# Decoder layer on one core: the order of next-sequence values, the projection, partial tiles, weight splits and the last feed-forward

**Profiler page.** The page is one execution under the profiler, slowest core; times in us unless marked ns, Lnnn a source line. Parts: engine busy times, 40 slices in busy tenths (PEclk is TensorE's granted clock), DMA queues, the critical chain, the costliest instruction groups (busy, mean ns, idle before and its releaser), DMA issues.

```text
span 2219.5 us, 54614 instructions
## 1 busy us (share of the span) xinstructions
PE 2122.1 (96%) x18572; PEld 1867.9 (84%) x18572; DVE 1483.1 (67%) x4548; ACT 1128.9 (51%) x2568; POOL 691.3 (31%) x847
## 2 busy tenths in 40 slices
PE   7998789999999999999999999999999999999998
PEld 6888678888888888888888888888888888888887
DVE  5454467677766766776777767666777777677664
ACT  5544455555555554555545555545555455555452
POOL 2000223333333333333333333333333333333331
PEclk9999899999999999999999999999999999999999
DMA  8997532233323333322333233333223332333310
GB/s 258 289 290 216 147 73 64 63 67 72 69 51 75 76 76 76 76 64 63 64 72 74 50 71 76 76 76 76 66 64 62 70 76 50 69 76 76 76 44 10
DMA packets 180580, 196.58 MB, mean 89 GB/s; under 512 B 50130, under 2 KB 135154, under 8 KB 180466
## 3 DMA queue, kind: packets, MB, share of 16 engines
q1 hardware_dynamic: 180532, 195.94, 38.2%
HBM read 69.37 MB, written 58.87 MB: 58 GB/s over the span
## 4 chain that ended last, share of the span: by engine, by line
PE 82%; ACT 7%; DVE 5%; issue 3%; DMA 2%; POOL 1%; SPq 1%; ACTq 0%; POOLq 0%; DVEq 0%
PE ps L1190 13%; PE ps L1372 11%; PE ps L1230 9%; PE ps L1231 9%; PE ps L1338 5%; PE ps L1266 5%; PE ps L1199 4%; PE ps L1213 3%; ACT probs L649 3%; PE ps L1281 3%; PE ps L1255 3%; PE ps L1171 3%; PE ps L1356 3%; PE ps L1140 2%; PE ps L1154 2%
## 5 line engine op out<-in xcount | busy, mean ns | idle before, releaser
L1230 PE MATMUL ps<-r_h,w 128*128 128x256 f16 x2048 | 461.9, 273 | 1.1 <-DVE r_l L838 1.1
L1231 PE MATMUL ps<-r_l,w 128*128 128x256 f16 x2048 | 460.6, 273 | 0.0
L852 DVE CUSTOM_DVE_ANT_0 junk<-ps,causal 128x128 bf16<-128x128 f32 (+1 forms) x1024 | 330.8, 356 | 132.1 <-PE ps L1255 122.0
L498 POOL TENSOR_SCALAR_AFFINE_SELECT probs<-probs 128x512 f32<-128x512 f32 x256 | 163.4, 638 | 471.4 <-ACT probs L649 467.7
L624 ACT ACTIVATE p2r<-ps,low 128x77 f32<-128x77 f32 x1024 | 242.2, 338 | 43.9 <-DVE low L891 43.2
L512 POOL TENSOR_TENSOR p<-p2r,inv 128x308 f32<-128x308 f32 x256 | 200.5, 783 | 198.0 <-DVE inv L902 193.7
L1372 PE MATMUL ps<-vo_h,p2t 128*128 128x256 f32 (+1 forms) x1280 | 239.4, 290 | 8.0 <-DVE p2t L909 8.0
L1230 PEld LDWEIGHTS ps<-r_h,w 128*128 128x128 f16 x2048 | 200.0, 98 | 35.0 <-issue 9.5
L587 ACT ACTIVATE r_h<-ps 128x512 f16<-128x512 f32 x256 | 148.8, 597 | 155.7 <-PE ps L1231 139.6
L522 POOL TENSOR_SCALAR var_eps<-mv 128x2 f32<-128x2 f32 x96 | 21.0, 219 | 655.2 <-DVE mv L827 655.2
L838 DVE SCALAR_TENSOR_TENSOR r_l<-ps,r_h 128x512 f16<-128x512 f32 x256 | 172.4, 684 | 76.5 <-ACT r_h L587 76.5
(11 more groups left out here) (145 smaller groups left out, 4797.1 us busy)
## 6 DMA issues: line engine op xcount, KB each, us to landing
vo_scratch<-vo_out SPq DMA_DIRECT2D x80, 448.0 KB, 4.4
vo<-vo_scratch SPq DMA_DIRECT2D x64, 512.0 KB
q_st<-p2t SPq DMA_DIRECT2D x192, 128.0 KB
k_bd<-p2t SPq DMA_DIRECT2D x192, 128.0 KB, 6.5
q<-q SPq DMA_DIRECT2D x128, 128.0 KB, 2.1
k_bd<-k_scratch SPq DMA_DIRECT2D x64, 154.0 KB, 3.5
x_in<-in_x SPq DMA_DIRECT2D x32, 256.0 KB, 2.7
out<-y SPq DMA_DIRECT2D x32, 256.0 KB, 6.4
```

The costliest lines, as they stand in the source:

```text
L852: dve.tensor_tensor_reduce(out=junk[:, e, b * P:b * P + width], in0=ps[:, bank + b, e * width:(e + 1) * width], in1=causal[:, (1 - b) * P: ...
L1230: pe.matmul(dst, w1[:, kk, m * P:(m + 1) * P], r0_h[:, kk, :], start=kk == 0, stop=False)
L1231: last = pe.matmul(dst, w1[:, kk, m * P:(m + 1) * P], r0_l[:, kk, :], start=False, stop=kk == KF - 1)
```

**Old kernel.**

| what | value |
|---|---|
| median of 3 runs (lowest to highest) | 2223.31 us (2220.95 to 2224.39) |
| the profiled execution's own time | 2221.23 us |
| its span | 2219.5 us |
| TensorE matmul busy | 2122.1 us (96%) |
| VectorE busy | 1483.1 us (67%) |
| ScalarE busy | 1128.9 us (51%) |
| GpSimd busy | 691.3 us (31%) |
| TensorE in the chain that ended last | 82% |
| mean granted TensorE clock | 0.992 |

**Task.**

```python
x = _layernorm(x + self_attention(x, w_qkv, b_qkv, w_proj, b_proj))      # 16 heads of 16
x = _layernorm(x + cross_attention(x, ctx, ctx, w_q, w_k, w_v, w_o))     # 16 heads of 64
h = s0 * ([x, -x] @ sign(k0)); h = relu(h) * 2                           # 512 -> 1024
h = s1 * (h @ sign(k1));       h = relu(h) * 2                           # 1024 -> 1024
h = s2 * (h @ sign(k2))                                                  # 1024 -> 256
return _layernorm(x + h)
```

**Modification.**

- In each stage of TensorE's list `self_values(i + 1)` moves from ahead of the projection to behind it; `Z_PJ` goes from 8 to 11, so that 11 instead of 8 pieces of `layer1` stand ahead of the projection and 6 instead of 9 behind it.
- On ScalarE `transposed_x(i + 1)` moves ahead of `self_probs(i, 3)`.
- Cross-attention's five tiles of transposed probabilities are taken as (4), (0, 1), (2, 3) instead of (0, 1), (2, 3), (4); tile 4 is the partial one. The third transposition moves ahead of the first output product in both groups.
- The splits of the later weights run in four chunks in slots 4 to 7 of groups 0 and 1 instead of at the group's end; the binary weights run in slots of groups 2 and 3.
- The first sequence's scores start two slots later, and its pairs 6 and 7 move into its stage.
- The added epsilon of the layer norm moves from GpSimd to VectorE.
- At the end the transposition of the last sequence uses bank 3 and stands between the two halves of `layer2(B - 2)`; the last `layer0` uses four banks and drops its wait for a bank, and the last `layer2` interleaves its halves.

```diff
@@ split weights
-        def split_pieces(job, part):
+        def split_chunks(job, part):
             if job == 3:
-                return qkv_pieces((wqkv_h, wqkv_l)[part]) + [(stage_p, (wp_h, wp_l)[part][:])]
-            return [(stage_q, (wq_h, wq_l)[part][:])]
+                pieces = qkv_pieces((wqkv_h, wqkv_l)[part]) + [(stage_p, (wp_h, wp_l)[part][:])]
+                return pieces[0:1], pieces[1:5], pieces[5:9], pieces[9:]
+            dst = (wq_h, wq_l)[part]
+            return [[(stage_q[:, c // 2, c % 2 * 512:(c % 2 + 1) * 512], dst[:, c // 2, c % 2 * 512:(c % 2 + 1) * 512])]
+                    for c in range(4)]
...
+        LAST_BANKS = (0, 1, 4, 5)
-        P2T_UNITS = ((0, 1), (2, 3), (4,))
+        P2T_UNITS = ((4,), (0, 1), (2, 3))
@@ gpsimd, inverse_deviation
-                pool.wait_ge(d_ag[n], nth(i, 2, 2))
-                pool.sem_inc(passed_pool, 1)
-                pool.tensor_scalar(var_eps[:, n, :], mv[:, n, :, 1], EPS, None, ALU.add).then_inc(g_ve[n], 1)
-                pool.wait_ge(g_ve[n], nth(i, 1, 1))
+                pool.wait_ge(d_ve[n], nth(i, 1, 1))
@@ scalar, attention
                 negated_max(i, 1)
+                if more:
+                    transposed_x(i + 1)
                 self_probs(i, 3)
-                if more:
-                    transposed_x(i + 1)
@@ scalar, preamble
-                    if (g, j) == (5, 5):
+                    if (g, j) == (5, 6):
                         negated_max(0, 0, (0, S))
+                    if g < 2 and j >= 4:
+                        split_high(g + 3, j - 4)
...
-                if g < 2:
-                    split_high(g + 3)
@@ vector, layer_norm_stats
+                dve.wait_ge(d_ag[n], nth(i, 2, 2))
+                dve.sem_inc(passed_dve, 1)
+                dve.tensor_scalar(var_eps[:, n, :], mv[:, n, :, 1], EPS, None, ALU.add).then_inc(d_ve[n], 1)
@@ vector, attention
-                if not first:
-                    self_max(i, 6)
-                    self_max(i, 7)
+                self_max(i, 6)
+                self_max(i, 7)
...
+                self_output(i, 1)
                 self_output_low(i, 0)
-                self_output(i, 1)
                 self_output_low(i, 1)
-                if more:
-                    self_values(i + 1)
...
                 layer_norm_stats(0, x1, i)
+                if more:
+                    self_values(i + 1)
+                layer_norm_apply(0, x1, x1, d_x1, i)
                 if not first:
                     relu_low(0, r1_h, r1_l, a_r1, d_r1, f, 0)
-                layer_norm_apply(0, x1, x1, d_x1, i)
@@ vector, preamble
-                    if g == 5 and j != 5:
-                        self_max(0, j - (j > 5), 0)
+                    if g == 5 and j >= 2 and j != 6:
+                        self_max(0, j - 2 - (j > 6), 0)
+                    if g < 2 and j >= 4:
+                        split_low(g + 3, j - 4)
+                    if (g, j) == (1, 1):
+                        coefficients()
+                    if (g, j) in ((2, 4), (2, 5)):
+                        binary_outer(j - 4)
+                    if (g, j) in ((3, 4), (3, 5), (3, 6)):
+                        binary_middle(j - 4)
...
-                if g == 0:
-                    coefficients()
-                if g < 2:
-                    split_low(g + 3)
-                if g in (2, 3):
-                    binary_weights(g - 2)
@@ tensor, attention
-            Z_PJ, Z_LN, Z_XT = 8, 17, 19
+            Z_PJ, Z_LN, Z_XT = 11, 17, 19
...
                 filler0(7)
-                if more:
-                    self_values(i + 1)
                 layer1_until(f, 0, Z_PJ)
...
                 last.then_inc(pe_pj, 1)
+                if more:
+                    self_values(i + 1)
                 layer1_until(f, Z_PJ, Z_LN)
...
                 layer1_until(f, 20, 22)
+                cross_transposes(i, 0, 2)
                 cross_output(i, 0, 0)
-                cross_transposes(i, 0, 2)
                 cross_output(i, 0, 1)
...
                 layer1_until(f, 22, 24)
+                cross_transposes(i, 1, 2)
                 cross_output(i, 1, 0)
-                cross_transposes(i, 1, 2)
                 cross_output(i, 1, 1)
@@ tensor, preamble and end
-                    if (g, j) == (5, 0):
+                    if (g, j) == (5, 2):
                         pe.wait_ge(const_pool, N_CONST)
                         pe.wait_ge(d_v, 1)
                         pe.wait_ge(q_stacked, 112)
                         pe.wait_ge(k_stacked, 96)
...
-            for b in range(TB):
-                layer2(B - 2, b)
-            pe.wait_ge(d_y3, nth(B - 2, 2, 1))
-            transposed_x2(B - 1)
+            layer2(B - 2, 0)
+            transposed_x2(B - 1, 3)
+            layer2(B - 2, 1)
             pe.wait_ge(d_y3, nth(B - 2, 2, 2))
             for m in range(KF):
-                layer0(B - 1, m)
+                layer0(B - 1, m, LAST_BANKS)
             layer1_until(B - 1, 0, 4 * KF)
-            for b in range(TB):
-                layer2(B - 1, b)
+            for blocks in (range(0, 6), range(6, KF)):
+                for b in range(TB):
+                    layer2(B - 1, b, blocks, 6)
```

More of the change, by code:

```diff
@@ L205, in decoder_layer @@
         passed_dve, passed_pool = sem("passed_dve"), sem("passed_pool")
-        g_ve = [sem(f"g_ve{n}") for n in range(3)]
+        d_ve = [sem(f"d_ve{n}") for n in range(3)]
         g_rs = [sem(f"g_rs{n}") for n in range(3)]
@@ L447, in _ @@
                 if g == 0:
-                    sp.wait_ge(w_low[3], 1)
+                    sp.wait_ge(w_low[3], 4)
                     sp.dma_start(stage_q, w_q.rearrange("(k p) n -> p k n", p=P)).then_inc(w_in[4], 16)
                 if g == 1:
-                    sp.wait_ge(w_low[4], 1)
+                    sp.wait_ge(w_low[4], 4)
                     sp.dma_start(kb0, k0.rearrange("(k p) n -> p k n", p=P)).then_inc(kb_in[0], 16)
@@ L540, in context_weights_high, with split_high @@
                 act.activation(first_part(w_h, c), first_part(w, c), ACT.Copy).then_inc(w_high[n], 1)
-            def split_high(job):
+            def split_high(job, c):
                 act.wait_ge(w_in[job], 48 if job == 3 else 16)
-                for src, dst in split_pieces(job, 0):
+                for src, dst in split_chunks(job, 0)[c]:
                     last = act.activation(dst, src, ACT.Copy, scale=SPLIT_SCALE[job])
@@ L664, in attention @@
                 negated_max(i, 1)
-                self_probs(i, 3)
                 if more:
                     transposed_x(i + 1)
+                self_probs(i, 3)
                 if not first:
@@ L723, in attention, with transposed_x2 @@
                     relu(1, r1_h, pe_z1, a_r1, f, 3)
-            def transposed_x2(f):
+            def transposed_x2(f, bank=0):
                 act.wait_ge(pe_x2t, nth(f, 1, 1))
-                act.activation(x2t_h[:], ps[:, 0, :], ACT.Copy).then_inc(a_x2t, 1)
+                act.activation(x2t_h[:], ps[:, bank, :], ACT.Copy).then_inc(a_x2t, 1)
             context_weights_high(0, 0)
@@ L763, in _ @@
             attention(B - 1, False, B - 2, more=False)
-            transposed_x2(B - 1)
+            transposed_x2(B - 1, 3)
             for u in range(4):
-                relu(u % 2, r0_h, pe_z0, a_r0, B - 1, u)
+                relu(LAST_BANKS[u], r0_h, pe_z0, a_r0, B - 1, u)
             residual(B - 1, False)
@@ L777, in context_weights_low, with split_low @@
                                   ALU.subtract).then_inc(w_low[n], 1)
-            def split_low(job):
-                dve.wait_ge(w_high[job], 1)
-                for (src, dst), (_, top) in zip(split_pieces(job, 1), split_pieces(job, 0)):
+            def split_low(job, c):
+                dve.wait_ge(w_high[job], c + 1)
+                for (src, dst), (_, top) in zip(split_chunks(job, 1)[c], split_chunks(job, 0)[c]):
                     if SPLIT_SCALE[job] == 1.0:
@@ L1014, in attention, with transposed_x2, ffn_sum @@
                     relu_low(1, r1_h, r1_l, a_r1, d_r1, f, 3)
-            def transposed_x2(f):
+            def transposed_x2(f, bank=0):
                 dve.wait_ge(a_x2t, nth(f, 1, 1))
-                dve.tensor_tensor(x2t_l[:].rearrange("p a b -> p (a b)"), ps[:, 0, :],
+                dve.tensor_tensor(x2t_l[:].rearrange("p a b -> p (a b)"), ps[:, bank, :],
                                   x2t_h[:].rearrange("p a b -> p (a b)"), ALU.subtract).then_inc(d_x2t, 1)
-            def ffn_sum(f, b):
+            def ffn_sum(f, b, bank=0):
                 dve.wait_ge(a_y3, nth(f, 1, 1))
                 dve.wait_ge(pe_z2, nth(f, 2, b + 1))
-                dve.scalar_tensor_tensor(y3[:, b, :], ps[:, b, 0:D], ffn_coef[:, 3:4], y3[:, b, :],
+                dve.scalar_tensor_tensor(y3[:, b, :], ps[:, bank + b, 0:D], ffn_coef[:, 3:4], y3[:, b, :],
                                          ALU.mult, ALU.add).then_inc(d_y3, 1)
```

(73 more changed lines are left out.)

**Predicted.** TensorE, busy 96% of the span with unchanged matmul work, was taken to bound every stage, so only its waits count. -16 + 20 - 4 - 7 - 5 + 1 - 3 = -14 gave 2209 us, within 2192 to 2221.

**Outcome.** Run time went up by 0.67%.

The change made the kernel slower: a median of 2236.92 us (2236.46 to 2241.51, four runs) against 2223.28 us (2220.95 to 2224.39, four runs) of the kernel before. The ratio is 1.0067, with a 95% interval of 1.005 to 1.0085, about 14.9 us. The profiled execution has a span of 2234.8 us and TensorE busy for 2125.8 us (95%), against 2122.1 us before: the work is nearly the same, and the idle time grew from 97 to 109 us.

What follows compares the result with a forecast made beforehand.

Steps and rivals of the forecast that it cites:

- the projection and the first layer norm: TensorE's stage: both keep as many matmuls ahead of them as before and gain nothing.
- a way to a slower result: Wait for `r_l` over 1 us per stage, second tile unit's copies losing 0.2 us: +31 and +2, time 2226 us.
- The moved values: Between layers 0 and 1: layer 1 must newly wait about 0.65 us for `r_l` in 31 stages, +20 us.
- The copy ahead of the exponential: ScalarE's copy of the next input, before a 0.78 us exponential: 0.5 of 0.75 us back per stage, -16 us.
- The causal mask: Mask behind the exponential: has room before the value products that need it; no cost given.
- The partial tile: Cross-attention's transposed probabilities: first copies halved, 8.0 us in 34 waits mostly vanish, some come back, -4 us.
- the second tile unit: Its copies have less TensorE work ahead, so some of the partial tile's removed waits come back there.
- The preamble: Before the stages: weight work in chunks -7 us, wait for stacked keys -5, later maxima give 1 back.
- The end: Last sequence: four banks and the earlier transposition remove a 1.8 us wait and more of the next, -3 us.

**Why the prediction was wrong.**

The kernel became 14.9 us slower, where 14 us faster was forecast. The main cause is two new waits of TensorE in every stage, both for a low part that VectorE writes. Together they cost about 40 us: with VectorE's write and TensorE's value matmuls put back in their old places, and all else as changed, the kernel took 2198.63 us, 25.1 us less than the kernel before.

- **The step that failed: VectorE's reordering was left out of the sum.** The forecast counted one new wait, and took the projection and the first layer norm to keep their matmuls and to gain and lose nothing. It put no price on a move that the diff shows and the list of parts ahead of it does not name: VectorE now writes the first `r1` low part after applying the layer norm. That write frees the PSUM bank which `layer1` piece 16 waits for. In the kernel before, the write ended 0.93 us ahead of that piece. In one stage of the kernel after it ended at 1065.50 us, while TensorE's work had ended at 1064.81 us: 0.74 us of idle time, once a stage. With this write alone put back, the kernel took 2216.13 us, 24.7 us less by the ratios; with the value matmuls already back in their old place, putting it back took off 22.0 us. Put late alone into the kernel before, it cost 28.9 us (2253.91 us). The missing term of +22 to +25 us turns the forecast's gain of 14 us into a loss. The forecast had also named a way to a slower result, a wait for the low part of `r0` of over 1 us a stage. That is not what happened: this wait was 0.54 us.
- **The moved values: mechanism right, size nearly.** The forecast said that layer 1, no longer behind the value matmuls, would await the low part of `r0`, for +20 us. The trace shows 0.54 us of idle time, and layer 1 starts 0.80 us after layer 0's end. Putting the values back alone took off 18.0 us (2220.26 us), and 15.3 us when the low part of `r1` was back in its place as well. The forecast took the projection to gain nothing. It gained a little: it starts 4.92 us after the value matmuls with both orders put back, and 5.10 us before. Yet the way from its start to the cross queries is then 7.05 instead of 6.89 us, so nothing of it is left.
- **The copy ahead of the exponential: right.** The forecast gave -16 us for it. The stage reaches its first value products 0.54 us earlier, 16 us over 30 stages, and TensorE's wait for the input's low part `xt_l` fell by 15.2 us. The causal mask had room, as forecast: TensorE's wait for it is 9.4 us before and after.
- **The partial tile: wrong, and hidden by the view.** The forecast gave -4 us for taking the partial tile of transposed probabilities first, and TensorE's wait for them fell from 8.0 to 0.4 us. But from the cross queries to the next stage, 24.34 us became 24.36 to 24.40 us in the four kernels with this part. The wait moved to the second tile unit, as the forecast feared, and there it stands before a weight load (PEld), which reads `p2t`, and not before a matmul. In the kernel after, VectorE writes the second unit's low part until 1020.55, and the next weight load starts at 1020.67, behind 0.27 us that the profile names "issue":

```profile
1019.86 0.69 DVE L914 TENSOR_TENSOR p2t<-ps,p2t 128x512 fp32r<-128x512 f32 x1
...
1020.20 0.97 PE L1385 MATMUL ps<-vo_h,p2t 104*128 104x256 f32 x4
...
1020.67 0.30 PEld L1385 LDWEIGHTS ps<-vo_h,p2t 128*128 128x128 f32 x2 [0.27 <-issue]
```

A row of the timeline can stand for several matmuls, and here it hides the gap: its four take 0.97 us, where four of the same shape take 0.64 us later in a stage of the same kernel. Before, the gap stood in the open, ahead of the first unit:

```profile
1088.19 0.64 PE L1385 MATMUL ps<-vo_h,p2t 104*128 104x256 f32 x4
```

```profile
1077.99 0.47 PE L1372 MATMUL ps<-vo_h,p2t 128*128 128x256 f32 x2 [0.19 <-DVE p2t L909]
```

The first of these rows is of the kernel after, the second of the kernel before. Even the idle time "issue" of the weight loads on this line fell, from 16.5 to 9.1 us, so only the distance between two points of the stage shows that nothing was gained. No run changed the tile order alone.

- **The preamble: -11 us forecast, about -8 us found.** The second packing of maxima in the first stage came at 235.72 instead of 243.91 us. TensorE's waits for `v2t_l` and for the stacked keys are gone in this execution (13.8 us), but one wait of 5.9 us is new, for ScalarE's `vo_out`. In the profiled executions of the three other kernels with this preamble, 2.3 to 2.6 us of the `v2t_l` wait came back, near the 2 us of the forecast, and the wait for `vo_out` was there too. The waits of ScalarE over the first 240 us of the kernel after show that this engine in turn waited for a store to memory, once for 7.6 us, right ahead of TensorE's wait:

```profile
ACT vo_out L583 <- DMA vo_scratch<-vo_out: 10.1, 5, 7.6
```

That store is outside of the changed lines; what delayed it was not tested. The same packing came at 233.34 to 238.06 us in the profiled kernels that share this preamble, so the gain is known only as 5.9 to 10.6 us.

- **The end: -3 us forecast, -2 us found.** From the last stage's first packing of maxima to the end, 94.36 us became 92.33 us. TensorE's waits after 2120 us in the kernel after show that the wait of the last layer 0 for a bank (1.8 us) is gone, and that layer 1 waits longer for the low part (1.1 us before):

```profile
PE ps L1243 <- DVE r_l L843: 3.8, 3, 2.2
PE ps L1226 <- DVE y L1028: 0.7, 1, 0.7
```

Without the two waits, the terms found by the traces are -16 for the copy, about +1 for the tile, -8 for the preamble and -2 for the end. They make -25 us, against 25.1 us measured with both orders put back. The two waits add about 40 us by the runs, 16 for the values and 24 for the low part, which gives +15 us, against 14.9 us measured. The agreement is closer than the terms are known: that of the preamble alone varies by 5 us.

The Trainium skill, page "Perfetto Trace Analysis", section "Optimization Strategy", says to find the gaps on the engine that is to be optimized and the instruction whose semaphore update ends each of them. The trace after agrees: its largest row, 42.3 us in 63 gaps, names the low part. What would have caught the error ahead of the change is the same question asked the other way round: of each instruction that moves on another engine, which TensorE instruction awaits it, and how long before that one does it end? For the `r1` low part the trace before has the answer: it ended 0.93 us ahead of piece 16. The two halves of the layer norm's application take 0.73 us from 1061.73 us on, so a write of 0.66 us behind them would end at about 1063.1 us, while piece 16 began at 1062.00 us: an estimate of 1.1 us of waiting a stage, from rows of the kernel before alone. With the write alone put late, 0.97 us of idle time were measured.

**What to carry to other kernels.**

When a saturated engine awaits others by counts, a diff has to be read engine by engine: for every instruction that moves later, find who waits for its semaphore and compare the two times in the trace before. Here a 0.7 us write moved behind a layer norm's application cost 22 to 25 us, more than any of the intended moves gained. An independent piece of work between a producer and its reader is cover for the producer's last steps on the other engines; before moving it, look at when those steps end. And judge a gain by the distance between two fixed points of a stage and not by the row of waits alone, which can fall while the gap stands under another name.

**What was not expected of the hardware.**

A wait can appear in the weight loads' row as "issue" while the matmul row beside it shows only a longer group: 0.27 us before a weight load that began 0.12 us after VectorE's write had ended, and 0.97 us instead of 0.64 us for a merged group of four matmuls.

The granted clock of TensorE does not explain the difference. Over the stages, from 300 to 2120 us, it was 1.00 in the kernel before and in the kernel after. Over whole executions its mean was 0.987 to 0.992 in the fourteen of the kernel before that ran beside the experiments, which took 2221.22 to 2228.68 us, and 0.990 to 0.992 in the four of the kernel after, which took 2236.46 to 2241.51 us.
